# Attention B: aggregates and gates with tokens on partitions, the gated tile transposed before the output projection

**Profiler page.** How to read it: one execution, slowest core, us unless ns; L and a number is a source line. 1 busy time by engine, 2 the same in 40 slices (tenths; PEclk the granted TensorE clock), 3 DMA queues, 4 the chain that set the end, 5 groups by cost and what they waited for, 6 DMA issues and landing times.

```text
span 297.1 us, 4749 instructions; the slowest of 8 cores (294.1 to 297.1 us)
## 1 busy us (share of the span) xinstructions
PE 257.4 (87%) x1615; PEld 215.4 (73%) x1615; DVE 211.5 (71%) x498; ACT 154.9 (52%) x315; POOL 139.3 (47%) x132
## 2 busy tenths in 40 slices
PE   7579761999997799599899999899988999898895
PEld 5458530856654578489799898699987989897784
DVE  7877892668826759875596978849688596847544
ACT  8653200666672243414596848268483676846242
POOL 9730197000000206873577669375693948271300
PEclk9959955699999999969799999599997999999998
DMA  6978997000001500430000402104020000000001
GB/s 149 256 222 113 119 117 81 1 6 2 2 3 64 221 0 1 159 127 0 0 3 0 160 1 69 57 0 159 2 95 32 0 3 0 0 2 0 0 3 35
DMA packets 7767, 16.83 MB, mean 57 GB/s; under 512 B 1280, under 2 KB 3840, under 8 KB 7744
## 3 DMA queue, kind: packets, MB, share of 16 engines
q1 hardware_dynamic: 6960, 15.42, 20.1%
q10 hardware_dynamic: 784, 1.11, 3.2%
HBM read 13.06 MB, written 0.26 MB: 45 GB/s over the span
## 4 chain that ended last, share of the span: by engine, by line
PE 49%; DVE 22%; issue 10%; DMA 7%; POOL 5%; ACT 4%; SPq 1%; ACTq 0%; DVEq 0%; POOLq 0%
PE psum L1127 9%; PE psum L1473 9%; DMA qs<-mT 5%; PE psum L1323 4%; PE psum L1499 4%; PE psum L1227 3%; DMA U<-in_wqk 3%; PE psum L1244 2%; PE psum L1138 2%; DVE kst L957 2%; PE psum L1207 2%; PE psum L1158 2%; PE psum L1335 2%; PE psum L1459 2%; DVE big_lo L906 2%
## 5 line engine op out<-in xcount | busy, mean ns | idle before, releaser
L815 DVE CUSTOM_DVE_ANT_0 xn<-psum,maskrow 128x512 f32<-128x512 f32 (+1 forms) x64 | 27.3, 487 | 12.9 <-PE psum L1207 12.5
L646 ACT ACTIVATE relu<-psum,bias,scale 128x256 f32<-128x256 f32 x64 | 31.8, 568 | 6.5 <-PE psum L1460 4.9
L414 POOL TENSOR_TENSOR w_lo<-w_raw,w_hi 128x512 fp32r<-128x512 f32 (+1 forms) x24 | 29.2, 1226 | 11.8 <-DVE w_hi L887 11.8
L577 ACT ACTIVATE U<-psum 128x512 f32<-128x512 f32 (+1 forms) x48 | 22.1, 531 | 23.4 <-PE psum L1232 23.4
L1473 PE MATMUL psum<-attn,vsb 128*128 128x256 f32 x128 | 32.5, 400 | 0.0
L950 DVE TENSOR_TENSOR attn<-relu 128x512 f32<-128x512 f32 x32 | 28.5, 896 | 4.5 <-ACT relu L646 4.4
L1473 PEld LDWEIGHTS psum<-attn,vsb 128*128 128x128 f32 x128 | 24.8, 203 | 3.0
L363 POOL TENSOR_TENSOR varied<-mv,eps 128x2 f32<-128x2 f32 (+1 forms) x8 | 1.6, 203 | 53.7 <-DVE mv L748 53.6
L449 POOL TENSOR_TENSOR kvinv<-kvss,expo 128x8 f32<-128x8 f32 x8 | 13.1, 1636 | 25.3 <-DVE kvss L996 25.3
L1227 PE MATMUL psum<-qs,ks 128*128 128x512 f32 (+1 forms) x64 | 18.3, 386 | 7.3 <-DMA qs<-mT 7.3
L464 POOL TENSOR_TENSOR g_lo<-gated,g_hi 128x256 fp32r<-128x256 f32 x16 | 12.7, 795 | 18.3 <-ACT g_hi L694 18.2
(11 more groups left out here) (208 smaller groups left out, 783.2 us busy)
## 6 DMA issues: line engine op xcount, KB each, us to landing
w_raw<-in_wb SPq DMA_DIRECT2D x8, 896.0 KB, 4.6
ffn_raw<-in_w SPq DMA_DIRECT2D x3, 768.0 KB, 10.3
qs<-U SPq DMA_DIRECT2D x12, 128.0 KB, 9.7
ks<-U ACTq DMA_DIRECT2D x8, 128.0 KB, 9.9
qw_raw<-in_wq SPq DMA_DIRECT2D x4, 256.0 KB, 5.5
U<-in_wqk SPq DMA_DIRECT2D x2, 384.0 KB, 7.2
xres<-in_x SPq DMA_DIRECT2D x2, 256.0 KB, 3.6
ks<-U SPq DMA_DIRECT2D x4, 128.0 KB, 12.0
```

Source lines behind the costliest of these rows:

```text
L414: pool.tensor_tensor(w_lo[p % 2][:, at], w_raw[p % 2][:, at], w_hi[p % 2][:, at].bitcast(F32), ALU.subtract).then_inc(w_lo_set, 1)
L577: act.activation(PT[:, k % 2, g, 512 * j:512 * j + n], bank[P2_BANKS[j][0]][:, 0:n], ACT.Exp, scale=float(DH) ** -0.5).then_inc(p2_exp, 1)
L646: act.activation(relu[hh][:, j, :], bank[SIM_BANKS[j // 2]][:, (j % 2) * OWN:(j % 2 + 1) * OWN], ACT.Relu, bias=bias[p % 2][:, j, hh:hh + ...
L815: last = dve.tensor_tensor_reduce(masked[:, (3 * n + j) % 2, c:c + w], bank[to][:, c:c + w], maskrow[:, S - w:S], 1.0, -3.0e38, ALU.add, A ...
```

**Timings so far.**

| what | value |
|---|---|
| median of 3 runs | 299.36 us (299.10 to 299.99) |
| profiled execution's own time | 299.23 us |
| span of its slowest core | 297.1 us (cores 294.1 to 297.1) |
| granted TensorE clock, mean by core | 0.917 to 0.939 |
| busy: PE, PEld, DVE, ACT, POOL | 257.4, 215.4, 211.5, 154.9, 139.3 us |
| chain of waits by engine | PE 49%, DVE 22%, issue 10%, DMA 7%, POOL 5%, ACT 4% |

**Task.**

```python
# attention B, after the layernorm; 16 heads, DK = 64, DV = 128, model width 256
queries, gates = split(tokens @ Wqg)          # per head 64 and 128 columns
keys, values = split(tokens @ Wkv)
queries, keys, values = l2norm(queries), l2norm(keys), l2norm(values)
sim = einsum('bhid,bhjd->bhij', queries, keys)
attn = square(relu(1.0 - r * (1.0 - sim)))
aggr = einsum('bhij,bhjd->bhid', attn, values)
out = tanh(norm(aggr)) * aggr / norm(aggr) * tanh(silu(gates))
out = out * exp(ls_hws)                       # one factor per head
x = x + out.reshape(tokens, H * DV) @ Wo
```

**Modification.** Gates and aggregates are computed with own tokens on partitions. The squares are summed by ScalarE's `accum_out` in place of the matmuls against ones. VectorE multiplies aggregate, gate and norm factor in one operation per token tile and head, one loop step later; TensorE transposes the product into bank XB; ScalarE copies it out as the high part and VectorE (before: GpSimd) subtracts for the low part. The projections of both heads of a pair accumulate in ZB and are added to `res` by one operation. The last pair is handled apart, by head, with its factor applied at the end as before.

```diff
             def aggregate_squares(p, hh):
-                act.activation(agg2[hh][:, :], bank[AGG_BANKS[hh]][:, 0:OWN], ACT.Square).then_inc(agg2_set, 1)
-            def gated_high(p, hh):
-                act.wait_ge(gated_set, 2 * p + hh + 1)
-                act.activation(g_hi[hh][:, :], gated[hh][:, :], ACT.Copy).then_inc(g_hi_set, 1)
+                act.wait_ge(agg_mm, 2 * p + (hh + 1 if p == LAST else 2))
+                for t in range(TO):
+                    act.activation(squared[:, hh, t, :], agg_of(p, t, hh), ACT.Square, accum_out=ssq[:, hh, t:t + 1]).then_inc(ssq_set, 1)
+            def gated_high(p):
+                act.wait_ge(gt_mm, p + 1)
+                act.activation(g_hi[p % 2][:, :, :].rearrange("p h t -> p (h t)"), bank[XB], ACT.Copy).then_inc(g_hi_set, 1)
...
                 if cur:
-                    aggregate_squares(p, 0)
-                    gated_high(p, 0)
+                if cur and prv:
+                    gated_high(p - 1)
+                if cur and nxt:
+                    aggregate_squares(p, 0)
+                    aggregate_squares(p, 1)
                 if nxt:
                     gates_out(p + 1)
...
-            def gate_aggregate(p, hh):
-                dve.tensor_tensor(gated[hh][:, :], bank[AGG_BANKS[hh]][:, 0:OWN], gate[p % 2][:, hh, :], ALU.mult).then_inc(gated_set, 1)
+            def gate_aggregate(p):
+                dve.wait_ge(factor_set, p + 1)
+                for t in range(TO):
+                    for hh in range(2):
+                        last = dve.scalar_tensor_tensor(gated[p % 2][:, t, hh, :], agg_of(p, t, hh), norm[:, 3, hh, t:t + 1], gate[p % 2][:, t, hh, :],
+                                                        ALU.mult, ALU.mult)
+            def gated_low(p):
+                dve.wait_ge(g_hi_set, p + 1)
+                dve.tensor_tensor(g_lo[p % 2][:, :, :].rearrange("p h t -> p (h t)"), bank[XB],
+                                  g_hi[p % 2][:, :, :].rearrange("p h t -> p (h t)").bitcast(F32), ALU.subtract).then_inc(g_lo_set, 1)
+            def add_pair(p):
+                dve.wait_ge(o_mm, p + 1)
+                dve.tensor_tensor(rows, bank[ZB], rows, ALU.add).then_inc(x_b, 1)
...
             def aggregate(p, hh):
-                if hh == 0 and p >= 1:
-                    pe.wait_ge(nsq_set, p)
-                if hh == 1 and p + 1 < NPAIR:
-                    pe.wait_ge(kmax_set, p + 2)
-                for j in range(TB):
-                    pe.wait_ge(attn_set, 4 * p + 2 * hh + j // 2 + 1)
-                    last = pe.matmul(bank[AGG_BANKS[hh]][:, 0:OWN], vsb[p % 2][:, j, hh, :], attn[hh][:, j, :],
-                                     start=(j == 0), stop=(j == TB - 1))
+                if hh == 0 and p >= 1:
+                    pe.wait_ge(gated_set, p)
+                pe.wait_ge(attn_set, 4 * p + 2 * hh + 2)
+                for t in range(TO):
+                    for j in range(TB):
+                        last = pe.matmul(agg_of(p, t, hh), attn[hh][:, j, t * P:(t + 1) * P], vsb[p % 2][:, j, hh, :],
+                                         start=(j == 0), stop=(j == TB - 1))
...
-            def output_squares(p):       # the matmuls against ones
+            def transpose_gated(p, nxt):
+                pe.wait_ge(gated_set, p + 1)
+                if nxt:
+                    pe.wait_ge(qt_lo, p + 3)
+                for hh in range(2):
+                    for t in range(TO):
+                        last = pe.transpose(bank[XB][:, hh * OWN + t * P:hh * OWN + (t + 1) * P], gated[p % 2][:, t, hh, :], ident)
+            def project_out(p, nxt):
+                pe.wait_ge(g_lo_set, p + 1)
+                if nxt:
+                    pe.wait_ge(silu_set, p + 3)
...
             # TensorE, end of the loop step
-                if prv and (nxt or not cur):
-                    project_out(p - 1, 1)
                 if cur:
                     aggregate(p, 0)
                 if cur and nxt:
+                    aggregate(p, 1)
+                if cur and prv:
+                    transpose_gated(p - 1, nxt)
+                if cur and nxt:
                     project_gates(p + 1)
-                if cur:
-                    aggregate(p, 1)
-                    project_out(p, 0)
-                    output_squares(p)
+                if p == LAST:
+                    aggregate(p, 1)
+                    transpose_last(0)
+                if cur and prv:
+                    project_out(p - 1, nxt)
+                if p == LAST:
+                    transpose_last(1)
+                    project_last(0)
+                    project_last(1)
...
             # VectorE, the loop step
                 if prv:
                     output_factor(p - 1)
-                    add_head(p - 1, 0)
+                if prv and cur:
+                    gate_aggregate(p - 1)
+                if p >= 2:
+                    add_pair(p - 2)
...
-                    add_head(p - 1, 1)
...
-                if cur:
-                    gate_aggregate(p, 0)
+                if prv and cur:
+                    gated_low(p - 1)
                 if cur and p + 2 < NPAIR:
                     high_out(p + 2)
-                if cur:
-                    gate_aggregate(p, 1)
```

More of the change, by code:

```diff
@@ L46 @@
 QW = 2 * 2 * DK
+NWO = 4
 FF = 704
@@ L160, in program @@
         attn = [sb(f"attn{hh}", [P, TB, OWN]) for hh in range(2)]
[L161 to L166, removed]
+        silu = sb("silu", [P, TO, 2, DV])
+        gate = [sb(f"gate{i}", [P, TO, 2, DV]) for i in range(2)]
+        squared = sb("squared", [P, 2, TO, DV])
+        ssq = sb("ssq", [P, 2, TO])
+        gated = [sb(f"gated{i}", [P, TO, 2, DV]) for i in range(2)]
+        g_hi = [sb(f"g_hi{i}", [P, 2, OWN], F32R) for i in range(2)]
+        g_lo = [sb(f"g_lo{i}", [P, 2, OWN], F32R) for i in range(2)]
         nsq = sb("nsq", [P, 2, TO])
@@ L201, in program @@
             "w_hi_set", "w_lo_set", "qw_in", "qw_hi_set", "qw_lo_set"))
-        (k_mm, q_mm, kv_mm, g_mm, kss_mm, qt_mm, sim_mm, agg_mm, ss_mm, o_mm) = (sem(n) for n in (
-            "k_mm", "q_mm", "kv_mm", "g_mm", "kss_mm", "qt_mm", "sim_mm", "agg_mm", "ss_mm", "o_mm"))
+        (k_mm, q_mm, kv_mm, g_mm, kss_mm, qt_mm, sim_mm, agg_mm, gt_mm, o_mm) = (sem(n) for n in (
+            "k_mm", "q_mm", "kv_mm", "g_mm", "kss_mm", "qt_mm", "sim_mm", "agg_mm", "gt_mm", "o_mm"))
         (ksq_set, k_hi_set, k_lo_set, qsq_set, v_copied, vsq_set, silu_set, gate_set) = (sem(n) for n in (
@@ L209, in program @@
             "kmax_set", "vred_set", "vmax_set", "kpow_set", "vpow_set", "bias_set", "scale_set"))
-        (relu_set, attn_set, agg2_set, gated_set, g_hi_set, g_lo_set) = (sem(n) for n in (
-            "relu_set", "attn_set", "agg2_set", "gated_set", "g_hi_set", "g_lo_set"))
+        (relu_set, attn_set, ssq_set, gated_set, g_hi_set, g_lo_set) = (sem(n) for n in (
+            "relu_set", "attn_set", "ssq_set", "gated_set", "g_hi_set", "g_lo_set"))
         (nsq_set, npow_set, norm_set, weight_set, tanh_set, factor_set, x_b) = (sem(n) for n in (
@@ L243, in program, with agg_bank, agg_of @@
         SIM_BANKS = [5, 6]
-        def out_bank(n):
-            return ZB if n < H - 1 else XB
-        AGG_BANKS = [7, 5]
+        AGG_BANK, LAST_BANK = 7, 0
+        LAST_T = [XB, YB]
         KSS_BANK, KSS_AT = 5, OWN
-        NSS_BANK, NSS_AT = 7, OWN
+        LAST = NPAIR - 1
+        def agg_bank(p, hh):
+            return bank[LAST_BANK if p == LAST and hh else AGG_BANK]
+        def agg_of(p, t, hh):
+            c = (2 * t + hh) * DV
+            return agg_bank(p, hh)[:, c:c + DV]
         LN_TILES = (TB, TB, TB, TO)
@@ L1019, in output_squares, with last_low @@
+            def last_low(hh):
+                dve.wait_ge(g_hi_set, LAST + hh + 1)
+                dve.tensor_tensor(g_lo[LAST % 2][:, hh, :], bank[LAST_T[hh]][:, 0:OWN],
+                                  g_hi[LAST % 2][:, hh, :].bitcast(F32), ALU.subtract).then_inc(g_lo_set, 1)
             def output_squares(p):
-                dve.wait_ge(ss_mm, p + 1)
-                dve.tensor_scalar(nsq[:, :, :].rearrange("p h t -> p (h t)"), bank[NSS_BANK][:, NSS_AT:NSS_AT + 2 * TO], NORM_EPS ** 2, None,
-                                  ALU.max).then_inc(nsq_set, 1)
+                dve.wait_ge(ssq_set, 2 * TO * (p + 1))
+                dve.tensor_scalar(nsq[:, :, :], ssq[:, :, :], NORM_EPS ** 2, None, ALU.max).then_inc(nsq_set, 1)
@@ L1034, in output_factor, with add_last @@
                 dve.tensor_tensor(norm[:, 3], norm[:, 1], norm[:, 2], ALU.mult).then_inc(factor_set, 1)
[L1036 to L1040, removed]
-                    dve.wait_ge(res_set, 1)
-                if n == H - 1:
-                    dve.wait_ge(x_b, n)
+            def add_pair(p):
+                dve.wait_ge(o_mm, p + 1)
+                if p == 0:
+                    dve.wait_ge(res_set, 1)
+                else:
+                    dve.wait_ge(x_b, p)
```

(70 more changed lines are left out.)

70 lines of the change are left out of this document (36 added, 34 removed).

**Effect.** New time over old: 1.0041, so close to no change.

| what | before | after |
|---|---|---|
| median time, 6 runs each | 299.24 us | 300.47 us |
| range | 298.33 to 299.99 | 300.31 to 300.81 |
| ratio, 95% interval | | 1.0041 [1.0024, 1.0058] |
| span, slowest core of the profile | 297.1 us | 298.5 us |
| busy PE, DVE, ACT, POOL, that core | 257.4, 211.5, 154.9, 139.3 | 251.4, 201.7, 154.6, 127.9 us |

The account below looks back on a forecast made before the run. The prediction took TensorE's own work and the waits it meets to bound the kernel. Work about -0.1 us, waits +1.7 less about 1.4, so +0.3 us a step, near 2 us over seven, end neutral: 300.8 us, between 295.5 and 305.

Parts of the forecast that it names:

- TensorE's own work hardly changes: TensorE in a loop step: ones matmuls go (0.98 us), transposes come (0.5), aggregates 3.8 against 3.5 us; net about minus 0.1 us.
- A new wait of 1.1 us for Silu: Projection in each step: Silu ends near 2.6 us after the transposes, the gates' matmuls near 1.5; wait about 1.1 us.
- The second aggregate waits 0.6 us for its squared scores: Second aggregate of a step: it comes sooner and may wait some 0.6 us for VectorE's squared scores.
- The waits for the queries mostly go, those for `res` go: TensorE's 1.63 us wait for normalised queries, about every other step, mostly goes; the wait for `res`, up to 0.5 us, goes.
- Their sum, +0.3 us a step and 2 us over seven: Attention B's loop: +1.7 less about 1.4 us, or +0.3 us a step, near 2 us slower over seven steps.
- The end is neutral: End of attention B: shorter way to the last projection, but norm's power, tanh and factor after the last low part; neutral.
- The strongest way to the other side: Loop steps: without the queries' wait the clock stays at 1.00, three steps fall from 18.3 to 17.1 us; kernel about 296 us.

**Why the prediction was right in its total and wrong in its parts.**

The forecast was 300.8 us between 295.5 and 305, more likely slower than faster; measured were 300.47 us, against 299.24 us before. The main cause of the 1.2 us is the end of attention B: from the last similarities to the last addition the kernel takes 12.6 us on every core where it took 10.6 us. The steps before it are 1.4 us shorter. With only the end mended (the last pair's first aggregate in a bank of its own, and the last norm started ahead of the low parts) the tail was 10.8 us and the kernel took 297.86 us, ratio 0.9976 [0.9945, 1.0007] against 1.0041 unmended. So the total was near by luck: a loss of 2 us was forecast for the steps, where there was a gain of 1.4 us, and nothing for the end, where 2.0 us were lost. (0.7 us of the gain and of the loss are one and the same: one head's projection, six matmuls of 0.12 us, moved out of the steps into the end.)

- **TensorE's own work hardly changes (forecast -0.1 us a pair).** Held. In the chain of the last pair the 32 short aggregate instructions took 3.8 us (2.02 and 1.79) where 16 took 3.5 us (twice 1.73), as forecast, and four transposes 0.44 us; the eight instructions against ones, 0.80 us in the chain before, are gone. The estimate of 0.12 us for a short instruction came from matmuls of one column, which took that long too. The Trainium skill (TensorE: Matmul & The Clock Gate, section Back-to-back issue gap) says that the spacing of weight load and matmul pairs is set by both. These rows agree: matmuls of 1 and of 128 columns took 0.12 us alike, each with a weight load of its own.
- **A new wait of 1.1 us for Silu.** There: 0.86 to 0.88 us in each of six steps, 5.2 us. The reason given was wrong: the high copy and four squares were thought to hold Silu up, so that it would end 2.6 us after the transposes; it ended 2.15 us after them. The squares started every 0.25 us, and ScalarE came to Silu 0.10 us after TensorE's last gates matmul. The wait is Silu itself, since the projections are written into the bank that Silu reads.
- **The second aggregate waits 0.6 us for its squared scores.** Mis-sized: 0.6 us in all, in two of the steps.
- **A wait that the forecast did not have.** In three steps the first aggregate started 0.7 us late, 2.1 us in all; in the step looked at it started 0.10 us after the gated product of the pair before had left their bank.
- **The waits for the queries mostly go, those for `res` go.** The second went, from 1.7 us to nothing. The first fell from 3.7 to 2.0 us. The forecast read one wait of 1.63 us as standing in every other step, 0.8 us a step; the kernel before has two such waits and one of 0.4 us in its seven steps, 0.5 us a step, and half of it stayed.
- **Their sum, +0.3 us a step and 2 us over seven.** This is the step that failed, in sign: the seven steps took 124.5 against 125.9 us. Its waits came out larger than forecast, not smaller; the term that it put at nothing is the granted clock, which it had only in its way to the other side. On the slowest cores, between 140 and 266 us, TensorE's idle time grew from 7.0 to 13.1 us, while its busy time fell from 119.0 to 112.9 us. The greater part of that fall is the low clock, which cost 6.8 us there before and 1.7 us after (means of all cores over the seven steps 6.2 and 1.9 us).
- **How much of the regained clock is time stays open.** With matmuls of 256 columns, 4.1 us in all, put into the queries' waits of the kernel before, the low clock's share fell from 6.2 to 3.4 us and the seven steps stayed at 125.9 us, with other waits for VectorE in place of those filled. So VectorE bounds part of these steps. What the change took off VectorE is then a likely second source of the gain, argued and not shown: between 140 and 266 us its busy time on the slowest core went from 97.6 to 88.5 us and GpSimd's from 83.4 to 74.7 us. No run isolated one of the moved operations.
- **"The end is neutral."** Wrong by 2.0 us. The forecast named the right thing, that the norm's power, tanh and factor come behind the last low part, but gave it no price. Starting that norm ahead of the low parts took 1.4 us off the end, which is GpSimd's power (1.02 us) and the small operations beside it, and the kernel took 298.52 us; pair 6's addition of 0.7 us, placed ahead of the norm's later steps in the same run, stayed in the chain. The 1.29 us wait of the last first aggregate, for a gated product that occupies its only bank, was not in the forecast at all; with a bank of its own the tail fell by 0.4 us, since the second aggregate must still wait for its scores.
- **The strongest way to the other side, a full clock and 296 us.** Half came. The low stretches cost 1.9 instead of 6.2 us, and three steps of the slowest core fell from 18.3 or 18.4 us to 17.3, 17.5 and 17.6 us, where 17.1 us was forecast. But the step behind them grew from 17.2 us to 18.6 us on the two cores where the clock fell in it and to 17.5 us on the others, and the end's 2.0 us came on top.

The Silu waits were a real cost, but not a free one to remove. With gates and transposes moved between the aggregates they vanished; the seven steps became only 2.1 us shorter, because the waits for the queries came back (4.0 us) and the clock fell again (6.4 us of low clock). With 256-column matmuls in those waits the same kernel lost only 1.7 us to the low clock and took 295.59 us, ratio 0.9872 [0.9849, 0.9894], 1.7% under the change as made (0.9872 / 1.0041).

**What to carry to other kernels.**

Price the end of a pipelined loop by its own chain, operation by operation, in the program order of each engine: 2.0 us here outweighed what seven steps gained, and starting one tiny operation ahead of the low parts, so that GpSimd's power ran while VectorE waited anyway, won back 1.4 us. Where a change moves work a step later, count it on both sides of the cut before calling one side a gain. Before adding up one engine's new waits, ask whether it alone sets the pace: fill its waits with work that changes nothing, and see step by step which steps get shorter; the others are bounded by another engine. A wait that is taken away can come back as another one, and as half clock behind it.

**What the runs showed of the hardware.**

- The granted clock fell in attention B in pieces of equal cost: the low clock of a core's seven steps came to nothing or close to 1.7, 3.4, 5.1 or 6.8 us. One such piece of the kernel before stands behind a wait of 1.64 us for the normalised queries, where the next aggregate took 3.62 us instead of 1.89 us:

```profile
186.94 1.09 PE L1440 MATMUL psum<-ident,qn 128*128 128x128 f32 x4 [1.64 <-DVE qn L973]
...
189.49 3.62 PE L1473 MATMUL psum<-attn,vsb 128*128 128x256 f32 x8
```

  Those are TensorE's two levels, 2.4 and 1.2 GHz. The Trainium skill (TensorE: Matmul & The Clock Gate, section HAM oscillation) describes a matmul loop in which the wait for a DMA lets the clock fall in every round. Here the waits were for VectorE, 1.6 us long, and the clock of the kernel before fell two to four times a core in seven steps.
- It was not idleness alone. In the kernel with gates and transposes between the aggregates, matmuls of two columns, back to back in such waits, left the low clock as it was (6.4 us with and without); matmuls of 256 columns over the same time took it down to 1.7 us. In the kernel before the change the two took it from 6.2 to 5.9 and to 3.4 us. The narrow ones were also plain f32 and the wide ones fp32r, which no run separates.
- A square with `accum_out` is two instructions on ScalarE, 0.28 and 0.20 us for 128x128, which overlap so that one starts every 0.25 us. Before, the square of 128x256 took 0.38 us.
- Two of VectorE's operations, both with two inputs in SBUF, were slow beside some of GpSimd's work: in one step of the kernel after, the 128x4 product of the norm took 1.25 us and a squared score tile 1.79 us, while GpSimd ran the low parts of the weights; near the end, where GpSimd rests, the same two took 0.16 and 0.69 us. Beside GpSimd's power of a 128x4 tile (213.20 to 214.20 us) a squared score tile took 0.69 us as well, so not all of its work does this. The Trainium skill (GPSIMD Engine Reference, section 1. Specifications) says that GpSimd shares its SBUF interfaces with VectorE, and names operations with two SBUF inputs as contending. The two slow ones agree, the one beside the power does not show it.

```profile
214.17 1.29 POOL L422 TENSOR_TENSOR wo_lo<-w_raw,wo_hi 128x512 fp32r<-128x512 f32 x1
214.23 1.25 DVE L1058 TENSOR_TENSOR norm<-nsq,ninv 128x4 f32<-128x4 f32 x1 [0.15 <-POOL ninv L462]
...
215.43 2.98 POOL L419 TENSOR_TENSOR w_lo<-w_raw,w_hi 128x512 fp32r<-128x512 f32 x2
215.48 1.79 DVE L958 TENSOR_TENSOR attn<-relu 128x512 f32<-128x512 f32 x1
```
